# Windowed attention, linear attention and experts on one core: the order in which two phases are merged is given by a table

**Trace summary.** One profiled execution on the slowest core, in us unless ns is written; L12 is line 12 of the kernel. 1 busy time (PEld: TensorE's weight loads), 2 busy tenths in 40 slices (PEclk: granted clock), 3 DMA queues, 4 the chain that ended last, 5 costly groups with the idle time before them and its releaser, 6 DMA issues.

```text
span 7292.1 us, 137264 instructions
## 1 busy us (share of the span) xinstructions
PE 6427.0 (88%) x57524; PEld 3298.9 (45%) x57524; DVE 4765.2 (65%) x9656; ACT 3717.2 (51%) x7105; POOL 414.4 (6%) x164
## 2 busy tenths in 40 slices
PE   6988889888899888998888998889988899888897
PEld 4444444444444444444444444444444444444442
DVE  4666666666666666666666666666666666666665
ACT  3555455555445554455545555445555455554453
POOL 0000000000000000000000000000000000000000
PEclk9999999999999999999999999999999999999998
DMA  1000000000000000000000000000000000000000
GB/s 44 8 21 21 21 14 16 13 21 21 19 13 12 21 21 21 15 9 20 21 21 14 17 12 21 21 21 10 12 21 21 21 15 13 16 21 21 14 15 20
DMA packets 93089, 131.08 MB, mean 18 GB/s; under 512 B 22080, under 2 KB 75456, under 8 KB 91968
## 3 DMA queue, kind: packets, MB, share of 16 engines
q1 hardware_dynamic: 92480, 122.30, 6.6%
HBM read 19.45 MB, written 12.85 MB: 4 GB/s over the span
## 4 chain that ended last, share of the span: by engine, by line
PE 67%; DVE 23%; ACT 6%; issue 2%; SPq 1%; DMA 1%; DVEq 0%; ACTq 0%
PE lbank L605 35%; PE wbank L605 27%; PE wbank L715 5%; DVE vbd L1157 3%; DVE qf L1249 2%; DVE pr L1170 2%; DVE mx L1168 2%; DVE lrs L1202 2%; DVE qf L1259 1%; ACT ex L1000 1%; DVE xh L1140 1%; SPq L572 1%; ACT rs L946 1%; ACT rs L948 1%; ACT xw L935 1%
## 5 line engine op out<-in xcount | busy, mean ns | idle before, releaser
L605 PE MATMUL wbank<-kbd,qs 128*49 128x196 f32 x8192 | 936.4, 348 | 74.1 <-DVE pr L1170 74.1
L963 ACT ACTIVATE pts<-wbank 98x392 f32<-98x392 f32 x1024 | 505.9, 494 | 862.2 <-PE wbank L715 857.9
L993 ACT ACTIVATE ex<-lbank,cst 112x512 f32<-112x512 f32 x896 | 585.0, 684 | 555.3 <-PE lbank L605 554.9
L1259 DVE TENSOR_TENSOR qf<-qf,lbank 128x392 f32<-128x392 f32 x1024 | 536.1, 558 | 445.9 <-PE lbank L605 433.5
L1235 DVE SCALAR_TENSOR_TENSOR kf<-ex,lbank 112x512 f32<-112x512 f32 x896 | 590.2, 684 | 361.7 <-ACT ex L993 356.3
L1042 POOL TENSOR_TENSOR kbd<-ks,cst 128x1568 f32<-128x1568 f32 x128 | 361.7, 2836 | 6608.3 <-DVE ks L1149 6608.3
L1000 ACT ACTIVATE ex<-lbank,cst 128x392 f32<-128x392 f32 x1024 | 558.0, 585 | 349.6 <-PE lbank L605 345.5
L960 ACT ACTIVATE pr<-pr 113x392 f32<-113x392 f32 x1024 | 537.7, 525 | 372.5 <-DVE pr L1170 371.7
L605 PEld LDWEIGHTS wbank<-kbd,qs 128*49 128x49 f32 x8192 | 477.4, 127 | 549.6 <-issue 327.9
L1249 DVE SCALAR_TENSOR_TENSOR qf<-ex,lbank 128x392 f32<-128x392 f32 x1024 | 537.4, 558 | 285.8 <-ACT ex L1000 275.0
L1168 DVE TENSOR_REDUCE mx<-wbank 113x8 f32<-113x392 f32 x1024 | 574.7, 561 | 211.7 <-PE wbank L605 193.4
(11 more groups left out here) (160 smaller groups left out, 9300.5 us busy)
## 6 DMA issues: line engine op xcount, KB each, us to landing
qf<-lxh SPq DMA_DIRECT2D x512, 98.0 KB, 2.2
xsa<-lxparts SPq DMA_DIRECT2D x512, 49.0 KB, 1.9
xin<-x_dram SPq DMA_DIRECT2D x32, 392.0 KB, 4.6
xsb<-lxparts SPq DMA_DIRECT2D x256, 49.0 KB, 1.9
out_dram<-yo SPq DMA_DIRECT2D x32, 392.0 KB, 3.2
qf<-weights_dram SPq DMA_DIRECT2D x1, 1600.0 KB, 10.4
qf<-consts_dram SPq DMA_DIRECT2D x1, 1536.0 KB, 13.6
cst<-consts_dram SPq DMA_DIRECT2D x1, 1434.0 KB, 10.4
```

What stands on the lines that cost most here:

```text
L605: return nc.tensor.matmul(dst, lhsT, rhs, start=start, stop=stop)
L963: nc.scalar.activation(pts[:, (u - 2) % PTS_SLOTS, :, :, :].rearrange("p a b (m q) -> p (a b) m q", m=2), bank[0:2 * WTOK, :].rearrange("p ...
L993: nc.scalar.activation(ex[0:TILE, s[1] % 3, :], bank[0:TILE, :], ACT.Exp, bias=C("minus1", TILE)).then_inc(e_ready, 1)
L1259: V.tensor_tensor(qf[:, u, :], qf[:, u, :], bank[:, 0:HALF], ALU.mult).then_inc(qn_ready, 1)
```

**Old kernel.**

- time, median of 3 (lowest, highest): 7307.7 us (7297.58, 7316.55)
- profiled execution: time, span: 7293.88 us, 7292.1 us
- TensorE matmul busy: 6427.0 us (88%)
- VectorE busy: 4765.2 us (65%)
- ScalarE busy: 3717.2 us (51%)
- GpSimd busy: 414.4 us (6%)
- chain that ended last: PE 67%, DVE 23%, ACT 6%
- TensorE's longest waits in total: xh 102.3, lxparts 93.9, qf 81.6 and 47.5, pr 74.1, DMA xsb 66.6, gparts 57.7, ks 54.5 us

**Computes.**

```python
# attention phase: L0
h = window_partition(layer_norm(x, g1, be1), 7)
x = window_reverse(wmsa(h, qkv_w1, ..., HEADS)) + x      # softmax over 49 tokens, 4 heads
x = ffn(layer_norm(x, g2, be2), ...) + x                  # exact gelu, 32 -> 128 -> 32
...                                                       # the same again, rolled by 3 and masked
# linear phase: L1
t = to_tokens(x)
q, k = elu(q) + 1.0, elu(k) + 1.0                         # 16 heads of 32
kv_cos = einsum('bshx,bshz->bhxz', k * cos, v)            # and kv_sin
o = (q_cos @ kv_cos + q_sin @ kv_sin) * denom
t = t + o @ dense_w.T + dense_b
t = t + top-2 of 8 experts of layer_norm(t)
```

**Modification.** The weights and the rule that spread the 153 linear steps over the attention steps go. A tuple of 93 numbers says how many linear steps follow each attention step. The order inside each phase, the instructions and the buffers stay.

```diff
--- before.py
+++ after.py
@@ -267,36 +267,17 @@
 
 
 
-WORK_W = {"load": 3, "center": 2, "norm": 2, "scale": 1, "qk": 2.14, "v": 2.14, "scores00": 4, "scores01": 4, "scores10": 5.6,
-          "scores11": 4, "tail": 0.98, "proj": 2.8, "hidden": 8, "ffn": 2.55}
-WORK_L = {"center": 2, "norm": 1.68, "scale": 0.59, "parts": 2, "turn": 4, "key": 1.56, "state": 3.5, "query0": 1.2, "query1": 0.85,
-          "denom": 4, "rparts": 3, "spread0": 1, "spread1": 1, "mix": 4, "gate": 2.5, "expert0": 1, "expert1": 1, "out": 2, "store": 4.2}
-TABLES = ("center", "norm", "key", "query", "denom", "gate", "state", "store")
-
-
-def share(table, s):
-
-    return table.get(s[0]) or table.get(f"{s[0]}{s[1]}") or table[f"{s[0]}{s[1]}{s[2]}"]
+AFTER = (3, 1, 0, 1, 2, 1, 0, 1, 0, 3, 1, 0, 2, 2, 2, 2, 2, 0, 2, 4, 2, 1, 1, 2, 0, 3, 5, 1, 0, 1, 1, 3, 1, 0, 2, 2, 1,
+         0, 1, 0, 3, 0, 0, 3, 2, 4, 3, 2, 1, 2, 0, 2, 0, 1, 0, 4, 5, 4, 0, 2, 1, 3, 1, 4, 8, 3, 1, 1, 1, 0, 1, 4, 0, 7,
+         0, 1, 4, 3, 1, 1, 1, 0, 2, 0, 1, 2, 1, 0, 3, 4, 0, 0, 0)
 
 
 def merged_steps():
 
-
-    w, l = window_steps(), linear_steps()
-    end = w.index(("ffn", 1, 0))
-    total = sum(share(WORK_W, s) for s in w[:end])
-    ltotal = sum(share(WORK_L, s) for s in l)
-    body, done, at, lat = [], 0, 0, 0
-    for k, s in enumerate(w):
+    left, body = iter(linear_steps()), []
+    for s, n in zip(window_steps(), AFTER):
         body.append(("W", s))
-        at += share(WORK_W, s)
-        gelus = s[0] == "hidden" or s[0] == "ffn" and s[2] == 0
-        while done < len(l) and (lat * total <= at * ltotal or k == end - 1):
-            if gelus and l[done][0] in TABLES and k < end - 1:
-                break
-            lat += share(WORK_L, l[done])
-            body.append(("L", l[done]))
-            done += 1
+        body += [("L", next(left)) for _ in range(n)]
     return body
```

**Effect.** Run time went down by 2.7%.

The kernel takes 7113.41 us (median of 4, 7099.48 to 7118.66) beside 7309.82 us for the kernel before: a ratio of 0.9732, 95% interval 0.9715 to 0.9749. That is 196 us, 6.3 us for each of the 31 merged images.

A forecast was written before the change was run, and what follows sets the result against it. TensorE was taken to bound the merged stretch. Waits shrinking by 5.4 us and growing by 3.8 us gave 1.6 us less an image, 31 times: 50 us, so 7258 us, range 7130 to 7390.

The forecast's parts named there:

- TensorE bounds the merged stretch: Merged stretch: TensorE busy 197.6 of 222 us, so at most about 24 us an image to be had.
- Waits at the image's start: Second query-key projection, values and first key step wait 1.81, 1.76 and 1.73 us; about 2.6 us go.
- Reciprocals: Second half's first spread waits 1.47 us for split reciprocals; a longer scores step in between removes about 2 us.
- The state: The state right behind the last key was to add 0.6 us of waits an image.
- the first denominator: The first denominator right behind its queries was to add 0.8 us of waits an image.
- the store: The store behind the last expert output was to add 0.9 us of waits an image.
- The gates in one piece: Gates on VectorE run some 9 us, TensorE has some 5.6 us before needing them: 1.5 us more.
- The total of the waits: Waits shrinking by 5.4 us and growing by 3.8 us an image: 1.6 us less, 31 times.
- the experts and smaller shifts: Experts ahead of the hidden layer and smaller shifts were to save 0.8 us an image.
- The strongest way to be slower: Gate block 3 us above its charge and queries 1.5 us: near 7400 us; chance of slower 0.30.
- the bunched queries beside the values: Query steps bunched beside the values stall on VectorE, costing 1.5 us in the slower case.
- the gate block: Holds back scores' maxima and, through ScalarE's exponential, the probabilities: 3 us more than charged in the slower case.

The follow-up runs named there:

- The start alone: New table only up to the first block's values, then no linear step until the old order caught up, then the old order: 7227.42 us (0.9889).
- the first part alone: New table up to the second block's second query-key projection, old order behind it: 7133.55 us (ratio 0.9758) against 7304.92 us before.
- run 145: Not a run's label: over the whole run of the kernel after (7113.41 us), TensorE's waits are 145 us less than in the kernel before.

**Why the prediction was right in direction and wrong in size.**

The prediction was 7258 us, 50 us faster, with a range from 7130 us; the kernel took 7113.41 us, 196 us faster. The main cause of the gain is the new order up to the second block's query-key projection, that is the start of an image and the key steps behind it: with that part alone the kernel took 7133.55 us against 7304.92 (171 us less), with the rest alone 7296.94. It acts through TensorE's waits (113 of 161 us between the profiled executions) and through a denser spacing of the same matmuls (some 60 us more, with 12 us given back to the clock), which goes with fewer changes between wide and narrow weights, 129 an image in place of 142.

**TensorE bounds the merged stretch, and its 24 us of idle time an image are all there is to gain.** The first half holds, the second failed. The same matmuls took TensorE 35 us less in sum, at a lower clock. The order sets how often TensorE changes between matmuls whose weight has more than 64 columns and narrower ones: 142 times an image before, 122 after. In one scores step with two key steps the stretch from scores to scores fell from 3.34 to 3.07 us without a wait in either, and with nothing else moved than these pairs the kernel took 7282.45 us against 7304.92. A product of 64 columns takes 0.91 us up to a start of the same width and 1.01 us up to a wide one, be that bf16 or fp32. Taking TensorE's busy time as fixed missed this term, about 78 us. The clock was put at nothing too, and took 40 us more than before.

**Waits at the image's start: 2.6 us less.** Right: in the median image the waits up to the first output batch fell from 6.8 to 4.3 us. The start alone brought 77 us, with a new wait of 1.04 us an image that its catching up made.

**Reciprocals: 2 us less.** Right in mechanism. The wait of 1.47 us for the split reciprocals is gone, and so are 0.5 us of query waits. When the new places of queries, reciprocals and spreads were added to the new order up to the second block's query-key projection, the kernel fell from 7133.55 to 7043.2 us, 90 us or 2.9 us an image. Of that, 1.7 us an image are waits. A part of what is left is the clock: around the start of the second block its lower level took 48 us before, 37 with the first part alone, and nothing with the new places.

**The state costs 0.6 us more, the first denominator 0.8, the store 0.9.** The denominator cost 0.78 us and the store 0.69. The state failed: TensorE's wait for its input `gs` fell, from 1.17 to 0.8 us an image, and that step of the sum had the wrong sign.

**The gates in one piece: 1.5 us more an image.** Right in the waits, 4.99 to 6.16 us in the median image between the output batches on either side, 1.2 us more. Too small in the whole: with the old places of gates, experts and store and all else as in the kernel after, the time was 7043.2 us in place of 7113.41, so they cost 70 us, 2.3 us an image. Between the profiled executions of these two kernels lie 54 us: waits 21, clock 51, and 18 the other way. So the larger term is the clock. In the 40 us around the router's matmuls and the first experts it is down to 1.2 GHz for a stretch in 27 of 31 images, in 6 before and in 17 with the old places restored, and the lower level took 97, 10 and 52 us there. In the first 10 us from the router's matmuls on it was down in 27 images with the new gates and in none with the old. The mean clock was 0.978 with the new gates and 0.985 with the old, and 0.007 of 7100 us is 50 us.

By the Trainium skill (TensorE: Matmul & The Clock Gate, "HAM oscillation — how this bites in real kernels") a kernel whose matmul bursts are cut by waits loses half of the time that it spends at the lower clock. The trace agrees in kind: in the run with the new key steps behind the old start, a product of 1.08 us at the full clock took 1.98 us at the lower.

**The total of the waits.** Forecast were 1.6 us less an image; the median image has 4.6 us less (23.5 to 18.9), and the run 145 us. The start was sized right. Besides the wrong sign of the state the mis-sized term is the one for the experts and smaller shifts, put at 0.8 us: taking the measured start, reciprocals, state, denominator, gates and store out of the 4.6 leaves nearly 3 us. They are small waits of 0.3 to 0.9 us, for queries, for `yt` and `ot` (the inputs of the mix and of the attention's projection), for the spreads of the first half, that went one by one.

**The strongest way to be slower.** It named the bunched queries beside the values and the gate block. The queries wait 1.00 us there, and less than before in sum. The path that it named from the gate block to the probabilities did open: the waits for `pts` rose from 8.4 to 63.2 us over the run, and stayed at 8.4 with the old places; in one image they are 0.34 us ahead of the gates, 0.37 among them and 0.51 behind. But those for `pr` fell from 74.1 to 16.7 with the same step. The gate block did cost more than charged, but 70 us and not the whole gain.

The waits (-145), the clock (+40) and the rest (-78) make the 183 us between the two profiled executions. That the rest comes from the spacing of TensorE's groups is shown for the pairs of key steps by their timeline and by their own run. That it is the change of width and not of type is read from the spacing of other neighbours, and for the remaining places it rests on the count; no run changed the width alone.

**What to carry to other kernels.**

Where TensorE is close to full, look at what one fixed group of matmuls takes from start to start in different company, and not at its waits alone: an order that keeps matmuls with wide and with narrow weights in longer runs gained here where the trace shows no idle time. Cut a changed order where both orders have done the same work, and time the pieces: here the winner still held a piece that cost 70 us. When two explanations change at the same places of the order, look for neighbours elsewhere in the trace where only one of them does. And a filler step placed right behind a transfer that lands late is no filler: four key steps ahead of the first scores step were part of a gain of 77 us, and the four behind it, where their input landed late, of a loss of 29.

**What was not expected of the hardware.**

A change between wide and narrow weights showed in TensorE's own spacing, whatever the type: a group of four fp32 matmuls over 512 columns with a weight of 64 took 0.91 us up to a follower of 49 columns and 1.01 us up to a wide one, bf16 or fp32, and 1.01 us up to one of 32 columns. A wide bf16 matmul over 392 columns took 0.17 us up to a wide follower of either type and 0.26 us up to a narrow one.

The granted clock depends on the order in which the same work stands: 0.985 with the pairs moved or the gates as before, 0.984 before, 0.978 after, 0.972 with the keys bunched behind the old start. That last run lost up to 89 us by it, more than its denser spacing gave (64). In it the waits for the transfer come to 66.6 us, the same as in the kernel before, yet the granted clock falls to 1.2 GHz in the stretch of the first scores steps in all 31 images, and before in 16 of 31. The one wait that is new there, 0.60 us for a bank, comes after the fall: a key matmul that starts 1.7 us before that wait ends already takes 0.63 us in place of 0.38. Why the same waits lower the clock in one order and not in the other stays open.
